# Sending the gates of the first FFN to all partitions through DRAM, with one stacked bias matmul and five early steps

## What was changed

The gates, once transposed, are stored to DRAM (32 rows of 626), and for each block of 128 hidden units two DMAs on ScalarE's queue read one expert's row each, repeated over 64 partitions, into GB. The SEL matmuls and the building of SEL go. VectorE adds the bias and multiplies by GB in one instruction that reads PSUM; ScalarE's ReLU writes the high part of HT, and VectorE's instruction for the low part takes the ReLU itself, one step later in its order. A group's loads go out as the group before is finished with each quarter of GB. The bias of the second layer is one matmul over 128 stacked partitions (high by high, high by low, low by high, zeros) in place of three over 32. TensorE does the first step of group 0 ahead of the transposes of the logits, and four more ahead of the wait for the gates, in the five accumulating banks.

```diff
@@ -171,12 +172,12 @@
               .rearrange("p (a b n) -> p a b n", a=2, b=NT)]
         HT = big(128, 0, 2, 2, KD, NP2)
         o = 4 * KD * NP2
-        IW = big(32, o, 2, NP2)
-        o += 2 * NP2
-        SEL = big(32, o, 16, 128)
-        o += 16 * 128
-        B2 = big(32, o, 2, G0, D)
-        assert o + 2 * G0 * D <= BIGW
+        IW = big(128, o, NP2)
+        o += NP2
+        B2 = big(128, o, G0, D)
+        o += G0 * D
+        GB = BIG[:, o:o + KD * NP2].bitcast(F32).rearrange("p (a n) -> p a n", a=KD)
+        assert o + KD * NP2 <= BIGW
         XS = big(TP, 0, 2, NT, D)
         AT = big(TP, 2 * NT * D, 2, NT, NP2)
         AG = big(128, 2 * NT * D + 2 * NT * NP2, 2, KD, NP2)
...
@@ -539,29 +545,39 @@
             for k in range(2):
                 act.wait_ge(work_full, WORK["GT"] + k + 1)
                 a, b = PARTS[k]
-                copy(IW[:, 0, TP * a:TP * b], bank_w(WORK["GT"] + k)[0:32, 0:TP * (b - a)], gt_hi)
+                copy(IW[:, TP * a:TP * b], bank_w(WORK["GT"] + k)[:, 0:TP * (b - a)], gt_hi)
+
+            def spread(g, c):
+
+                for e in range(2):
+                    r = 8 * g + 2 * c + e
+                    act.dma_start(GB[64 * e:64 * e + 64, c, :],
+                                  gate_rows[r:r + 1, :].partition_broadcast(64).rearrange("p a n -> p (a n)")
+                                  ).then_inc(spread_in[c], 16)
+
+            act.wait_ge(iw_out, 2)
+            act.dma_start(gate_rows, iw_rows).then_inc(gate_out, 16)
 
             def hidden(g):
                 for s in range(8):
                     cc, (c0, w) = s // 2, HALF[s % 2]
-                    k = WORK["FF"] + 16 * g + 2 * s
                     q = 8 * g + s
-                    act.wait_ge(work_full, k + 1)
-                    if q >= 2:
-                        act.wait_ge(f2_done, q - 1)
-                    act.activation(f1[q % 2][:, 0:w], bank_w(k)[:, 0:w], ACT.Relu,
-                                   bias=b1c[:, 4 * g + cc:4 * g + cc + 1]).then_inc(relu_done, 1)
                     if g >= 2 and s < NT:
                         act.wait_ge(ln_coef, g)
                         act.activation(HB[0:TP, s, :], HB[0:TP, s, :], ACT.Identity, bias=nmr[:, s:s + 1],
                                        scale=rs[:, s:s + 1]).then_inc(normed, 1)
                     act.wait_ge(f2_done, q + 1)
-                    copy(HT[:, g % 2, 0, cc, c0:c0 + w], f2[q % 2][:, 0:w], ht_hi)
+                    act.activation(HT[:, g % 2, 0, cc, c0:c0 + w], f2[q % 2][:, 0:w], ACT.Relu).then_inc(ht_hi, 1)
+                    if s % 2 and g < G0 - 1:
+                        spread(g + 1, cc)
 
             act.wait_ge(gates_ready, 1)
-            act.wait_ge(b2_in, 16)
+            act.wait_ge(b2_in, 48)
             for g in range(G0):
-                act.activation(B2[:, 0, g, :], b2f, ACT.Copy, scale=kg[:, 1, g:g + 1]).then_inc(b2_hi, 1)
+                act.activation(B2[:, g, :], b2f, ACT.Copy, scale=kg[:, 1, g:g + 1]).then_inc(b2_hi, 1)
+            act.wait_ge(gate_out, 16)
+            for c in range(KD):
+                spread(0, c)
             hidden(0)
             hi_unit(8)
             hidden(1)
...
@@ -775,33 +791,30 @@
             logits_back("LGB", logT[1], G0)
             pe.wait_ge(work_drained, WORK["LGB"])
             logits("LI", 4, 32)
+
+            def hidden(g, k, first=0, end=8):
+                weights(k)
+                for s in range(first, end):
+                    cc, (c0, cw) = s // 2, HALF[s % 2]
+                    early = g == 0 and s < NT
+                    b = acc(s) if early else work()
+                    three(b[:, 0:cw], [(wpart(k, kc, 0, 128 * cc, 128), wpart(k, kc, 1, 128 * cc, 128),
+                                        XT[:, 0, kc, c0:c0 + cw], XT[:, 1, kc, c0:c0 + cw])
+                                       for kc in range(KD)], True, True).then_inc(acc_full if early else work_full, 1)
+
+            hidden(0, 6, 0, 1)
             pe.wait_ge(work_drained, WORK["LIB"])
             logits_back("LIB", logT[0], 32)
+            hidden(0, 6, 1, NT)
             pe.wait_ge(gates_ready, 1)
-            for width, sl in ((32, None), (G0, 4)):
+            for width in (128, G0):
                 for t0, t1 in PARTS:
                     b = work()
                     for j in range(t0, t1):
-                        src = (gat[:, j, 0:4, :].rearrange("p a b -> p (a b)") if sl is None
-                               else gat[:, j, 4, 0:G0])
+                        src = gat4[:, j, :] if width == 128 else gat[:, j, 4, 0:G0]
                         last = pe.transpose(b[0:width, TP * (j - t0):TP * (j - t0 + 1)], src,
                                             ident[0:TP, 0:TP])
                     last.then_inc(work_full, 1)
-            pe.wait_ge(work_drained, WORK["FF"])
-
-            def hidden(g, k):
-                weights(k)
-                for cc in range(KD):
-                    for c0, cw in HALF:
-                        b = work()
-                        three(b[:, 0:cw], [(wpart(k, kc, 0, 128 * cc, 128), wpart(k, kc, 1, 128 * cc, 128),
-                                            XT[:, 0, kc, c0:c0 + cw], XT[:, 1, kc, c0:c0 + cw])
-                                           for kc in range(KD)], True, True).then_inc(work_full, 1)
-                        b = work()
-                        pe.matmul(b[:, 0:cw], SEL[:, 4 * g + cc, :], IW[:, 0, c0:c0 + cw],
-                                  start=True, stop=False)
-                        pe.matmul(b[:, 0:cw], SEL[:, 4 * g + cc, :], IW[:, 1, c0:c0 + cw],
-                                  start=False, stop=True).then_inc(work_full, 1)
 
             def second(g, k):
                 weights(k)
...
@@ -811,10 +824,9 @@
                     b = acc(j)[0:TP, :]
                     three(b, [(HT[:, g % 2, 0, cc, sl], HT[:, g % 2, 1, cc, sl], wpart(k, cc, 0),
                                wpart(k, cc, 1)) for cc in range(KD)], True, False)
-                    three(b, [(IW[:, 0, sl], IW[:, 1, sl], B2[:, 0, g, :], B2[:, 1, g, :])],
-                          False, True).then_inc(acc_full, 1)
-
-            hidden(0, 6)
+                    pe.matmul(b, IW[:, sl], B2[:, g, :], start=False, stop=True).then_inc(acc_full, 1)
+
+            hidden(0, 6, NT, 8)
             hidden(1, 7)
             second(0, 8)
             hidden(2, 9)
...
@@ -1281,7 +1293,12 @@
                             ).then_inc(work_drained, 1)
             dve.wait_ge(work_drained, k + 1)
             gates(5, 0)
+            did(dve.tensor_copy(gat4[:, :, 0:96].rearrange("p a (r n) -> p a r n", r=3),
+                                gat[:, :, 0:4, :].rearrange("p a b n -> p a (b n)").unsqueeze(2)
+                                .to_broadcast([TP, NT, 3, 32])))
+            settle()
             dve.nop().then_inc(gates_ready, 1)
+            did(dve.memset(iw_rows[:, N:NP2], 0.0))
             for n in range(4):
                 k = WORK["GT"] + n
                 t0, t1 = PARTS[n % 2]
...
@@ -1289,37 +1306,49 @@
                 dve.wait_ge(work_full, k + 1)
                 if n < 2:
                     dve.wait_ge(gt_hi, n + 1)
-                    minus(IW[:, 1, sl], bank_w(k)[0:32, 0:TP * (t1 - t0)], IW[:, 0, sl], work_drained)
+                    dve.tensor_copy(iw_rows[:, sl], bank_w(k)[0:32, 0:TP * (t1 - t0)]).then_inc(iw_out, 1)
+                    minus(IW[64:96, sl], bank_w(k)[64:96, 0:TP * (t1 - t0)], IW[64:96, sl], work_drained)
                 else:
                     dve.tensor_copy(gT[0:G0, sl], bank_w(k)[0:G0, 0:TP * (t1 - t0)]).then_inc(work_drained, 1)
 
             def second_bias(g):
 
                 dve.wait_ge(b2_hi, g + 1)
-                did(dve.scalar_tensor_tensor(B2[:, 1, g, :], b2f, kg[:, 1, g:g + 1],
-                                             B2[:, 0, g, :].bitcast(F32), ALU.mult, ALU.subtract))
+                did(dve.scalar_tensor_tensor(B2[32:64, g, :], b2f[32:64, :], kg[32:64, 1, g:g + 1],
+                                             B2[32:64, g, :].bitcast(F32), ALU.mult, ALU.subtract))
+
+            def ht_low(q):
+
+                g, s = divmod(q, 8)
+                cc, (c0, w) = s // 2, HALF[s % 2]
+                dve.wait_ge(ht_hi, q + 1)
+                dve.scalar_tensor_tensor(HT[:, g % 2, 1, cc, c0:c0 + w], f2[q % 2][:, 0:w], 0.0,
+                                         HT[:, g % 2, 0, cc, c0:c0 + w].bitcast(F32), ALU.max,
+                                         ALU.subtract).then_inc(ht_lo, 1)
 
             def hidden(g):
                 for s in range(8):
                     cc, (c0, w) = s // 2, HALF[s % 2]
-                    k = WORK["FF"] + 16 * g + 2 * s
                     q = 8 * g + s
-                    dve.wait_ge(work_full, k + 2)
-                    dve.wait_ge(relu_done, q + 1)
+                    early = q < NT
+                    k = WORK["FF"] + q - NT
+                    b = ps[s] if early else bank_w(k)
```

(51 more changed lines are left out.)

## What the kernel has to compute

```python
# FFN 1 (four groups of eight experts, 64 hidden units each), on z = layernorm(x)*g + b, 625 rows of 512
gw = topk_gate(x @ wg_group, 2, 4)                 # weights of the groups
for g in range(4):
    iw = topk_gate(z @ wg_inner[g], 2, 8)          # gate of each of 8 experts, zero for six of them
    moe = 0
    for e in range(8):
        h = relu(z @ W1[g, e] + b1[g, e])
        moe = moe + iw[:, e:e+1] * (h @ W2[g, e] + b2[g, e])
    y = layernorm(z + moe) * gln_g[g] + gln_b[g]
    out = out + gw[:, g:g+1] * y
return out + inp
```

## The kernel as it stood

| | us |
|---|---|
| median of 3 runs (lowest to highest) | 1160.54 (1156.93 to 1161.5) |
| profiled execution: its own time | 1162.81 |
| its span | 1161.0 |
| PE busy | 949.3 (82%) |
| VectorE (DVE) busy | 709.8 (61%) |
| ScalarE (ACT) busy | 460.4 (40%) |
| GpSimd (POOL) busy | 325.3 (28%) |

### One profiled run, no edit

The page is one execution under the profiler, slowest core; times in us unless marked ns, Lnnn a source line. Parts: engine busy times, 40 slices in busy tenths (PEclk is TensorE's granted clock), DMA queues, the critical chain, the costliest instruction groups (busy, mean ns, idle before and its releaser), DMA issues.

```text
span 1161.0 us, 17165 instructions
## 1 busy us (share of the span) xinstructions
PE 949.3 (82%) x5609; PEld 808.5 (70%) x5610; DVE 709.8 (61%) x1326; ACT 460.4 (40%) x785; POOL 325.3 (28%) x157
## 2 busy tenths in 40 slices
PE   3969879999659999957949434599999999999980
PEld 3747778887448677636839321599899999989970
DVE  7882686665855366495583683175366495554482
ACT  2311575542323334113121121265456575555660
POOL 4133100000001244130110035254335364444454
PEclk9979899999778999887969865599879999999995
DMA  7121100000941121121110005567458577656554
GB/s 241 53 73 57 53 0 1 1 1 1 335 175 37 37 73 37 37 73 55 37 55 1 0 1 156 198 210 251 164 168 276 188 257 249 204 197 217 195 181 133
DMA packets 45946, 135.68 MB, mean 117 GB/s; under 512 B 7209, under 2 KB 7590, under 8 KB 45646
## 3 DMA queue, kind: packets, MB, share of 16 engines
q1 hardware_dynamic: 38258, 125.04, 31.6%
q0 software_dynamic: 4480, 5.14, 1.7%
q10 hardware_dynamic: 3164, 4.91, 1.2%
HBM read 113.39 MB, written 21.67 MB: 116 GB/s over the span
## 4 chain that ended last, share of the span: by engine, by line
PE 65%; DVE 16%; issue 9%; POOL 4%; DMA 3%; ACT 2%; DVEq 1%; POOLq 0%; SPq 0%; ACTq 0%
PE bank L666 53%; PE bank L757 7%; DVE BIG L961 2%; POOL wsp L389 2%; POOL BIG L389 2%; DVE stats L968 2%; PE bank L684 1%; DVE Z L1013 1%; DMA U<-in_wmoe 1%; DVE HB L1116 1%; POOL BIG L422 1%; PE bank L890 1%; DVE Z L1017 1%; DMA BIG<-og_rows,slot 1%; DVE X L1340 1%
## 5 line engine op out<-in xcount | busy, mean ns | idle before, releaser
L666 PE MATMUL bank<-BIG 128*128 128x512 f32 (+6 forms) x1503 | 267.2, 336 | 0.0
L666 PEld LDWEIGHTS bank<-BIG 128*128 128x128 f32 (+3 forms) x1503 | 228.6, 193 | 32.6 <-issue 7.3
L385 POOL TENSOR_TENSOR wsp<-raw,wsp 128x1024 fp32r<-128x1024 f32 x36 | 90.7, 2537 | 478.8 <-ACT wsp L437 478.8
L666 PE MATMUL bank<-wsp,BIG 128*125 128x512 f32 (+1 forms) x612 | 157.1, 407 | 3.4 <-DVE BIG L961 3.4
L389 POOL TENSOR_TENSOR wsp<-raw,wsp 128x1024 fp32r<-128x1024 f32 x40 | 96.4, 2414 | 219.8 <-ACT wsp L437 131.4
L666 PEld LDWEIGHTS bank<-BIG,wsp 128*128 128x128 f32 x1080 | 142.7, 208 | 10.3 <-issue 8.3
L666 PE MATMUL bank<-BIG,wsp 128*128 128x256 f32 (+1 forms) x1080 | 142.9, 296 | 7.5 <-issue 7.5
L437 ACT ACTIVATE wsp<-raw 128x1024 fp32r<-128x1024 f32 x112 | 115.1, 1054 | 75.1 <-PE bank L666 74.6
L666 PEld LDWEIGHTS bank<-wsp,BIG 128*125 128x125 f32 (+1 forms) x612 | 113.1, 191 | 36.4 <-issue 11.9
L666 PE MATMUL bank<-wsp,XT 128*125 128x512 f32 x480 | 120.3, 414 | 4.8 <-issue 3.0
L666 PEld LDWEIGHTS bank<-wsp,XT 128*125 128x125 f32 x480 | 94.6, 198 | 30.2 <-issue 4.3
(11 more groups left out here) (204 smaller groups left out, 1030.2 us busy)
## 6 DMA issues: line engine op xcount, KB each, us to landing
raw<-in_wmoe SPq DMA_DIRECT2D x76, 512.0 KB, 4.4
HB<-in_wmoe SPq DMA_DIRECT2D x38, 512.0 KB, 4.4
U<-in_wmoe SPq DMA_DIRECT2D x38, 512.0 KB, 4.4
raw<-in_wstat SPq DMA_DIRECT2D x36, 512.0 KB, 3.4
xg_rows<-BIG SPq DMA_DIRECT2D x1, 6656.0 KB, 23.5
og_rows<-BIG SPq DMA_DIRECT2D x1, 6144.0 KB, 39.4
Z<-xg_rows SPq DMA_DIRECT2D x10, 512.0 KB, 4.3
og_rows<-Z ACTq DMA_DIRECT2D x9, 512.0 KB, 5.3
```

What stands on the lines that cost most here:

```text
L385: pool.tensor_tensor(low, raw[:, slot, :], hi.bitcast(F32), ALU.subtract).then_inc(weight_lo, 1)
L666: last = pe.matmul(o_, l, r, start=start and n == 0 and m == 0, stop=stop and n == len(terms) - 1 and m == 2)
```

## Expected

TensorE was taken to set the first FFN's end, with stretches paced by VectorE around the sums over groups. Net 35.4 - 4 - 4 + 4, about 32 us, gave 1128 us, with 1119 to 1139 holding 8 times in 10.

## Timing with the edit

The kernel now needs 3.5% less time.

The kernel after takes 1119.77 us (median of 4 runs, 1116.28 to 1122.11) against 1160.07 us before: ratio 0.9654, 95% interval 0.9619 to 0.9689, a gain of 40.3 us where 32 were forecast. The profiled executions have spans of 1119.5 and 1161.0 us.

What follows compares the result with a forecast made beforehand.

Steps and rivals of the forecast that it cites:

- the bias matmuls: Second layer of the first FFN: 40 stacked-bias matmuls go at 0.258 us each, gaining 10.3 us on TensorE.
- the gates' trip: Gates' DRAM store and load in the first FFN: 6.8 us, of which perhaps 4 us shows behind group 0's last steps.
- The SEL pairs: First layer of the first FFN: 32 SEL pairs of 0.48 us go, gaining 15.4 us on TensorE.
- where VectorE sets the pace: Groups 2 and 3: VectorE paces the steps, so only about half the SEL time is earned, 3 to 4 us less.
- The five early steps: Group 0, first layer: five steps of 1.93 us move ahead of the gates, filling TensorE's wait, 9.7 us gained.
- The shorter chain per step: One chained ScalarE pass per step goes with its handovers: 3 to 4 us back, mostly between groups 0 and 1.
- The slower way: Small gate loads: each of 16 pairs holds the steps 3.4 us, 54 us, giving about 1179 us; chance of slower 0.03.

## Looking back

### Why the prediction was right, and which of its terms were not

**The main cause.** The gain is TensorE's work that went, with the banks that it held and VectorE's order of work that went with it. With pairs of 32-row matmuls in banks of their own, two more bias matmuls a tile, the early steps late and VectorE's low part in the step of its product, all put back together, the stretch of the first FFN took 230.64 us, against 196.51 us with the change and 233.56 us before: 34.1 of 37.05 us. Put back singly, the bias matmuls cost 11.9 us, the pairs with their banks 10.9, VectorE's low part in the step of its product 6.7 and the early steps 0.8 us; another 3.8 us come only when all are put back. About 3 us are left for the pass of ScalarE that went less the cost of the gates' trip.

**The bias matmuls: right, with the wrong price and the wrong count.** The forecast took 10.3 us, 40 matmuls at the 0.258 us that 75 matmuls of a group average. Put back alone in kind, they cost 11.9 us in the stretch. Each is dearer: a pair of 32-row matmuls took 0.66 us and made the 12 matmuls of 128 rows beside it 0.20 us longer (2.99 against 2.79 us), 0.43 us for each. And a quarter is free: in the last group VectorE is still summing the group before, and what TensorE saves there only lengthens its wait ahead of the next transposes, 18.5 us with the matmuls and 22.4 us without. So it is about 30 at 0.43 us, 12.9 us, against 11.9 measured. The page "TensorEngine Tiling (Array Packing)" of the Trainium skill says under Key Properties that a change of tiling mode drains TensorE; the 0.20 us by which the 128-row matmuls grew beside 32-row ones agrees with that, if a 32-row matmul runs in another mode, which no trace here names.

**The SEL pairs: mis-sized, and for half of it the reason was another.** The forecast took 15.4 us, 32 pairs at 0.48 us, less 4 us where VectorE sets the pace. A pair is dearer: a step of the first layer takes 2.41 us with it and 1.74 us without, so 0.67 us, and the forecast's 1.93 us for the step's other matmuls holds only beside a pair. But less of it shows: with 27 pairs of matmuls put back into the steps' own banks, 18 us of TensorE's time, the stretch grew by 4.5 us only, since TensorE otherwise stood 9.6 us for banks and GpSimd and was slow behind such a wait (the ten matmuls of the last norm's bias took 8.64 us without the pairs and 4.75 with them). Put into banks of their own, as SEL had them, they cost 10.9 us: the bank is worth 6.4 us, since TensorE then has fewer steps that it may run ahead and waited 7.0 us for banks. The prediction counted durations on TensorE and no banks; the sum came out near (11.4 against 10.9 us) by chance.

**The five early steps: this term failed.** The forecast let all of 5 x 1.93 = 9.7 us count and took about 4 us off for the trip of the gates, 5.7 us net. With the steps moved back behind the gates the stretch grew by 0.8 us. The step of the prediction that failed is that TensorE's time ahead of the gates was free to gain: what it does there it lacks while the gates travel. It then stood 4.4 us (near the forecast's 4 us for the trip), and its granted clock was 0.59 and 0.73 in the two windows of 5 us from 345 us on; with the steps late it had work throughout these windows, at 1.00.

**The shorter chain per step: not shown by itself, and another term beside it.** The forecast gave 3 to 4 us for the pass through ScalarE that went. No run puts that pass back alone; it is in the 2.9 us that stay when all else is undone, less the gates' trip. What the sum did not have is VectorE's shift: with VectorE making the low part in the step of its product again, so that it waits for ScalarE in each step, the stretch grew by 6.7 us; TensorE's waits for banks rose from 6.1 to 9.9 us in total.

**The slower way did not come.** The forecast's case for slower was small loads that hold the steps for a full landing of 3.4 us each. The loads landed in 3.2 us, but those of later groups were out early enough: VectorE waited for a load once, 4.1 us in group 0. Issuing all eight loads of that group on ScalarE's queue, at up to 0.62 us each, held ScalarE's first pass at most 0.9 us more.

**The total.** Forecast: 32 us and a range of 1119 to 1139. Measured: 1119.77 us, at its edge. That the sum came this near is partly luck: 5 us too much for the early steps stand against 6.7 us for VectorE's shift, which it did not have. The terms outside the FFN were taken as unchanged. In the profiled executions the part behind it was 5.1 us shorter, while seven other executions of kernels that do the same work there took 615.0 to 629.6 us; no experiment here isolates those 5.1 us, and I don't count them for the change.

### What to carry to other kernels

Price a matmul by the time from step to step with it and without it, not by its own row or the average of its group, and ask of every bank that it holds how far the engine could run ahead without it. Work moved ahead of a wait pays only if something is left to do in the next wait. And compare stretches, not totals, when an edit changes the length of a program with a loop.

### What the runs showed of the hardware that I had not expected

Empty instructions in TensorE's program moved the total by 12 us. With 108 empty instructions ahead of a place where TensorE stands anyway, the kernel took 1107.33 us (1103.89 to 1110.31) against 1119.77 us. In the third pass of the last loop, which goes back to the first pass's branch of the body (tiles of 128 columns) after a pass in the other (256 columns), the kernel before waited 2.71 us and the kernel after 2.50 us for nothing that the profile names, and instruction transfers stood in that window; the padded kernel had no wait there, and its page counts 23 such transfers in place of 27. Three kernels with 40 or 54 matmuls more, each with its weight load, lacked the wait too: 615.0 to 617.4 us behind the FFN, against 622.0 to 633.2 us for those with the wait. Less what their stretch of the first FFN grew, the medians of the four kernels without the wait are 1105 to 1109 us, those of the kernel after and of the three others edited from it that have the wait 1115 to 1121 us. After the wait of 2.50 us the granted clock was 0.50 (1.2 GHz) in the next two windows of 10 us; without it 1.00. The kernel with all parts undone has a longer program still, by 104 matmuls, and had the wait (2.44 us): so it would be the place of the code, and not its length as such. Two of that kernel's eight executions were 9 and 14 us below their median; why, no run here shows. The Trainium skill's page "Runtime: NRT & Kernel Launch" says under Instruction fetch mechanics that a taken branch whose target isn't in the current window of two pages forces a fetch before execution can go on; the wait and the transfers agree with that, but which page the branch falls on can't be seen in these traces.

A 32-row matmul costs more than its own row shows: a pair of them with rows of 0.48 us made a step of the first layer 0.67 us longer (2.41 against 1.74 us), and a pair with rows of 0.66 us a tile of the second layer 0.86 us.

Matmuls can be nearly free all the same: 27 such pairs, 18 us of TensorE's time, lengthened the stretch by 4.5 us, and the kernel with them was 8.9 us faster in all, as it lacked the same wait.
